# Two engines' loops turned, bank jobs of even steps moved, and their row maxima transposed before they are split

### Which function is being tuned?

```python
def attention(x, qkv_w, proj_w, pe_w):          # 4 heads, key 16, n = 1024 positions
    qkv = conv1x1(x, qkv_w).reshape(b, 4, 2 * 16 + 32, n)
    q, k, v = jnp.split(qkv, [16, 32], axis=2)
    attn = softmax(einsum('bhdn,bhdm->bhnm', q, k) * SCALE, axis=-1)
    out = einsum('bhdj,bhij->bhdi', v, attn)
    return conv1x1(out + dwconv3x3(v, pe_w), proj_w)
...
for i in range(3):
    bf = bf + attention(bf, qkv_w[i], proj_w[i], pe_w[i])
    bf = bf + fmffn(bf, ...)     # fc1 (340), gelu, 4x4 rfft2 * cw, irfft2, fc2
```

### What does the change do?

ScalarE's loop begins at place 31 of the odd step and VectorE's at place 52 of it, with the odd step cut in two there; the other engines' loops stay. In even steps the qk, proj, v, transpose and fc1 jobs get other places. Also in even steps the negated row maxima are turned by TensorE as they are, in float32, and VectorE splits them in the bank on 16 partitions, writing bf16 parts to a piece of the tile `rest`, from which the DMA takes them.

```diff
@@ -685,6 +685,7 @@
 SUM_LAG = 2
 SPLIT_LAG = 2
 UNIT_LEAD = 8
+ACT_TURN, DVE_TURN = 31, 52
 def unit_at(place):
@@ -700,15 +701,15 @@
 DONE_AT = 1
 SPLIT_AT, INVERT_AT = 23, 25
-QK_AT = [[(0, 3), (3, 3)], [(0, 3), (2, 3)]]
-PROJ_AT = [[(1, 3), (2, 3)], [(1, 3), (2, 1)]]
+QK_AT = [[(0, 0), (1, 1)], [(0, 3), (2, 3)]]
+PROJ_AT = [[(2, 2), (3, 0)], [(1, 3), (2, 1)]]
 ROWS_AT, INV_AT = [(6, 1), (14, 1)], [(6, 3), (14, 3)]
-V_AT = [[(12, 2), (12, 3)], [(12, 2), (13, 2)]]
-V_T_AT = [[(13, 1), (13, 3)], [(15, 0), (15, 2)]]
-FC1_AT = [[(5, 1), (5, 3), (7, 3), (8, 3), (10, 3), (11, 3)],
+V_AT = [[(12, 2), (12, 2)], [(12, 2), (13, 2)]]
+V_T_AT = [[(13, 0), (13, 2)], [(15, 0), (15, 2)]]
+FC1_AT = [[(7, 1), (7, 2), (9, 0), (9, 2), (11, 3), (12, 0)],
           [(7, 0), (7, 1), (10, 0), (10, 3), (11, 0), (11, 2)]]
 GELU_AT = [(12, 1), (12, 1)]
@@ -790,6 +791,9 @@
     bank = ps(st, "bank", [P, HALF])
     bank16 = bank[:].bitcast(BF16)
+    turned = bank[0:UNITS, 0:P]
+    rows_e = rest[0:UNITS, 0:3 * P // 2].bitcast(BF16).rearrange("a (s n) -> a s n", s=3)
     x1_buf = [t[:].rearrange("p h n -> p (h n)").bitcast(F32).rearrange("p (t n) -> p t n", t=CT)
               for t in (*q_st, *k_st)]
@@ -859,7 +863,7 @@
             return 2 * j + 1 + n
         return per[kind] * (j + {"proj": -1, "qk": 2, "v": 1, "vt": 1}[kind]) + n
-    def run(eng, step, leave=None):
+    def run(eng, step, leave=None, turn=0):
@@ -867,9 +871,20 @@
         step(-1, -1, 1, False, False, True, True, False)
         step(0, 0, 0, True, False, True, True, False)
         step(1, 0, 1, True, True, True, True, False)
-        with eng.Fori(1, PAIRS - 1) as q:
-            step(2 * q, q, 0, True, True, True, True, True)
-            step(2 * q + 1, q, 1, True, True, True, True, True)
+        if turn:
+            step(2, 1, 0, True, True, True, True, True)
+            step(3, 1, 1, True, True, True, True, True, hi=turn)
+            with eng.Fori(1, PAIRS - 2) as q:
+                step(2 * q + 1, q, 1, True, True, True, True, True, lo=turn)
+                step(2 * q + 2, q + 1, 0, True, True, True, True, True)
+                step(2 * q + 3, q + 1, 1, True, True, True, True, True, hi=turn)
+            q = PAIRS - 2
+            step(2 * q + 1, q, 1, True, True, True, True, True, lo=turn)
+        else:
+            with eng.Fori(1, PAIRS - 1) as q:
+                step(2 * q, q, 0, True, True, True, True, True)
+                step(2 * q + 1, q, 1, True, True, True, True, True)
         q = PAIRS - 1
         step(2 * q, q, 0, True, True, True, False, True)
         step(2 * q + 1, q, 1, True, True, False, False, True)
@@ -921,7 +936,10 @@
                 at, half = slice(HALF * hf, HALF * hf + HALF), 2 * k + hf
                 sp.wait_ge(used["rows"], half + 1)
-                sp.dma_start(rows_d[hf].rearrange("s (a n) -> (s a) n", n=P), rows_t[:]).then_inc(rows_out, 16)
+                if hf != u:
+                    sp.dma_start(rows_d[hf].rearrange("s (a n) -> a s n", n=P), rows_e).then_inc(rows_out, 16)
+                else:
+                    sp.dma_start(rows_d[hf].rearrange("s (a n) -> (s a) n", n=P), rows_t[:]).then_inc(rows_out, 16)
                 sp.wait_ge(rows_out, 16 * half + 16)
                 sp.dma_start(q_st[u][KQ:KS, :, at],
                              rows_d[hf].rearrange("s (h n) -> s h n", h=HEADS)).then_inc(rows_in[hf], 16)
@@ -1180,10 +1198,12 @@
                     nc.scalar.activation(hid[rows, t, :], hid[rows, t, :], ACT.Gelu,
                                          bias=b_fc1[rows, t:t + 1]).then_inc(gelu_done, 1)
-            def step(j, q, s, attn, post, prep, early, ffn):
+            def step(j, q, s, attn, post, prep, early, ffn, lo=0, hi=CHUNKS * HEADS):
                 for c in range(CHUNKS):
                     hf, m = divmod(c, NT)
                     for h in range(HEADS):
+                        if not lo <= HEADS * c + h < hi:
+                            continue
                         if attn:
                             i = HEADS * c + h
                             if h == 0:
@@ -1220,7 +1240,7 @@
                         nc.scalar.activation(y_buf[2 * (i % 2) + n // 2][:, HALF * (n % 2):HALF * (n % 2) + HALF],
                                              y_ps[n], ACT.Silu).then_inc(y_ready, 1)
-            run(act, step, leave)
+            run(act, step, leave, turn=ACT_TURN)
         @block.vector
         def _(dve):
@@ -1240,6 +1260,9 @@
                     else:
                         dve.wait_ge(split_step, step)
+                    if n == 0:
+                        wait_from(dve, rows_out, 16 * (2 * j + 1))
                     dve.wait_ge(full["qk"], 2 * k + (n + 1))
                     nc.vector.tensor_scalar(parts[:, 0, at], bank[:], ROOT_SCALE, None,
                                             ALU.mult).then_inc(split_step, 1)
@@ -1338,6 +1361,15 @@
                     last = nc.vector.tensor_copy(v_t[(s + 1) % 2][:, 4 * n:4 * n + 4, :],
                                                  bank[:].rearrange("p (m c) -> p m c", m=4))
+                elif kind == "rows" and s == 0:
+                    nc.vector.tensor_copy(rows_e[:, 0, :], turned).then_inc(max_split, 1)
+                    dve.wait_ge(max_split, 4 * c + 1)
+                    nc.vector.tensor_tensor(turned, turned, rows_e[:, 0, :], ALU.subtract).then_inc(max_split, 1)
+                    dve.wait_ge(max_split, 4 * c + 2)
+                    nc.vector.tensor_copy(rows_e[:, 1, :], turned).then_inc(max_split, 2)
+                    dve.wait_ge(max_split, 4 * c + 4)
+                    last = nc.vector.tensor_tensor(rows_e[:, 2, :], turned, rows_e[:, 1, :], ALU.subtract)
                 elif kind == "rows":
                     last = nc.vector.tensor_copy(rows_t[:], bank16[0:3 * UNITS, 0:P])
                 elif kind == "inv":
@@ -1359,17 +1391,19 @@
                         last = nc.vector.tensor_copy(y, bank[:])
                 last.then_inc(used[kind], 1)
-            def step(j, q, s, attn, post, prep, early, ffn):
+            def step(j, q, s, attn, post, prep, early, ffn, lo=0, hi=CHUNKS * HEADS):
                 jobs = bank_jobs(s, attn, post, prep, early, ffn)
                 for c in range(CHUNKS):
                     hf, m = divmod(c, NT)
                     for h in range(HEADS):
+                        if not lo <= HEADS * c + h < hi:
+                            continue
                         place = HEADS * m + h
                         ahead, unit = unit_at(place) or (0, 0)
                         if ahead and (prep if hf + ahead > 1 else attn):
                             maximum(2 * j + hf + ahead, (hf + ahead) % 2, unit)
                         if prep if hf else attn:
-                            if place == SPLIT_AT:
+                            if place == SPLIT_AT and s:
                                 split_maxima(2 * j + 1 + hf, 1 - hf)
                             if place == INVERT_AT:
                                 invert_sums(2 * j + 1 + hf, 1 - hf)
@@ -1393,7 +1427,7 @@
                         last = nc.vector.tensor_tensor(x1_buf[i][:, t], x1_buf[i][:, t], y_buf[2 * (i % 2) + t], ALU.add)
                     last.then_inc(sum_done, 1)
-            run(dve, step, leave)
+            run(dve, step, leave, turn=DVE_TURN)
         @block.tensor
         def _(pe):
@@ -1429,6 +1463,9 @@
                     for m in range(4):
                         last = nc.tensor.transpose(bank[:, P * m:P * m + P],
                                                    v[:, P * (4 * n + m):P * (4 * n + m) + P], ident[:])
+                elif kind == "rows" and s == 0:
+                    pe.wait_ge(max_ready, UNITS * (2 * j + n) + 2 * UNITS)
+                    last = nc.tensor.transpose(turned, neg_max[:, 1 - n], ident[:])
                 elif kind == "rows":
                     pe.wait_ge(max_split, 4 * (2 * j + 1 + n) + 4)
                     last = nc.tensor.transpose(bank16[0:6 * UNITS, 0:P],
```

### What did one profiled run look like?

The page is one execution under the profiler, slowest core; times in us unless marked ns, Lnnn a source line. Parts: engine busy times, 40 slices in busy tenths (PEclk is TensorE's granted clock), DMA queues, the critical chain, the costliest instruction groups (busy, mean ns, idle before and its releaser), DMA issues.

```text
span 4947.6 us, 70526 instructions
## 1 busy us (share of the span) xinstructions
PE 4194.0 (85%) x17522; PEld 1494.0 (30%) x17522; DVE 3821.2 (77%) x4911; ACT 3719.8 (75%) x6655; POOL 2379.4 (48%) x3621
## 2 busy tenths in 40 slices
PE   3798788888898888889889888988988888898887
PEld 1233222332232233223323322322332332233234
DVE  7895487878888887887888788787878878787732
ACT  1221398888888888888888888888888888888842
POOL 6300005436544743654574365456437445643754
PEclk9898799999999999999999999999999999999988
DMA  5324323112121211222122121211312121121135
GB/s 208 138 116 176 92 48 65 34 28 43 27 46 27 39 35 25 48 52 40 33 35 38 24 46 27 40 33 32 67 26 46 27 39 33 25 46 26 21 143 201
DMA packets 128912, 283.50 MB, mean 57 GB/s; under 512 B 31088, under 2 KB 37744, under 8 KB 121712
## 3 DMA queue, kind: packets, MB, share of 16 engines
q1 hardware_dynamic: 128624, 280.95, 23.6%
HBM read 189.76 MB, written 91.10 MB: 57 GB/s over the span
## 4 chain that ended last, share of the span: by engine, by line
PE 39%; issue 19%; DVE 16%; ACT 10%; POOL 3%; DVEq 1%; ACTq 1%; DMA 0%; POOLq 0%; SPq 0%
PE pv_ps L1501 9%; PE bank L1469 8%; PE max_ps L1516 8%; PE s_ps L1487 7%; DVE neg_max L1270 6%; ACT max_ps L1203 5%; ACT prob L1193 3%; DVE att L1308 2%; PE bank L1451 2%; PE bank L1423 2%; DVE hid L1351 1%; PE bank L1443 1%; ACT hid L1180 1%; POOL z L1098 1%; DVE max_rest L1278 1%
## 5 line engine op out<-in xcount | busy, mean ns | idle before, releaser
L1270 DVE TENSOR_REDUCE neg_max<-max_ps 128x1 f32<-128x1024 f32 x1536 | 1868.4, 1217 | 449.2 <-PE max_ps L1516 401.4
L1193 ACT ACTIVATE prob<-s_ps 128x512 f32<-128x512 f32 x3072 | 1761.2, 614 | 527.9 <-PE s_ps L1487 480.4
L1203 ACT ACTIVATE max_ps<-max_ps,neg_max 128x1024 f32<-128x1024 f32 x1536 | 1696.1, 1104 | 86.0 <-DVE neg_max L1270 84.1
L1487 PE MATMUL s_ps<-q_st,k_st 99*128 99x512 bf16 x3072 | 1219.3, 401 | 111.1 <-ACT prob L1193 101.2
L1516 PE MATMUL max_ps<-k_st,q_st 96*128 96x512 bf16 x3072 | 981.2, 403 | 237.5 <-ACT max_ps L1203 210.4
L1501 PE MATMUL pv_ps<-prob,v_t 128*32 128x512 f32 x6144 | 877.4, 645 | 1.0 <-ACT prob L1193 1.0
L1098 POOL TENSOR_TENSOR z<-tmp 128x256 f32<-128x256 f32 x144 | 101.0, 727 | 1453.0 <-DVE tmp L1359 1451.2
L1487 PEld LDWEIGHTS s_ps<-q_st,k_st 99*128 99x128 bf16 x3072 | 302.4, 99 | 1145.8 <-ACT prob L1193 890.9
L1046 POOL TENSOR_TENSOR tmp<-hid 128x512 f32<-128x512 f32 (+1 forms) x288 | 324.6, 1180 | 592.1 <-ACT hid L1180 577.7
L1308 DVE SCALAR_TENSOR_TENSOR att<-v,w_pe,att 128x496 f32<-128x496 f32 (+3 forms) x768 | 592.0, 771 | 0.1
L1469 PE MATMUL bank<-z,w_fc 128*128 128x256 f32 (+3 forms) x2304 | 516.4, 359 | 46.9 <-DVE v L1336 24.8
(11 more groups left out here) (125 smaller groups left out, 3842.4 us busy)
## 6 DMA issues: line engine op xcount, KB each, us to landing
parts_scratch<-parts SPq DMA_DIRECT2D x48, 768.0 KB, 3.6
q_st<-parts_scratch SPq DMA_DIRECT2D x288, 128.0 KB, 6.8
k_st<-parts_scratch SPq DMA_DIRECT2D x288, 128.0 KB, 7.2
xa<-in_x SPq DMA_DIRECT2D x32, 1024.0 KB, 7.8
norm<-inv_scratch SPq DMA_DIRECT2D x384, 64.0 KB, 2.0
x_scratch<-xa SPq DMA_DIRECT2D x16, 1024.0 KB, 4.1
x<-x_scratch SPq DMA_DIRECT2D x12, 1024.0 KB, 5.5
fc_freq_scratch<-fc_f SPq DMA_DIRECT2D x3, 3072.0 KB, 9.8
```

The costliest lines, as they stand in the source:

```text
L1193: nc.scalar.activation(prob[c % 2][:, h, :], s_ps[i % 2][:], ACT.Exp).then_inc(prob_ready, 1)
L1203: nc.scalar.activation(max_ps[unit % 2][:], max_ps[unit % 2][:], ACT.Exp, bias=neg_max[:, odd, unit:unit + 1], accum_out=row_sum[:, odd, u ...
L1270: nc.vector.tensor_reduce(neg_max[:, odd, unit:unit + 1], max_ps[unit % 2][:], op=ALU.max, axis=AX.X, negate=True).then_inc(max_ready, 1)
L1487: nc.tensor.matmul(s_ps[i % 2][:], k_st[u][0:KS, h, P * m:P * m + P], q_st[u][0:KS, h, HALF * hf:HALF * hf + HALF], start=True, stop=True) ...
```

### How long did it take before?

| what | us |
|---|---|
| median of 3 runs | 4956.64 (4952.65 to 4961.54) |
| profiled execution | 4949.37, its span 4947.6 |
| TensorE busy | 4194.0 (85%) |
| VectorE busy | 3821.2 (77%) |
| ScalarE busy | 3719.8 (75%) |
| GpSimd busy | 2379.4 (48%) |
| row maxima (VectorE, L1270) | 1868.4 in 1536 |
| exponentials of scores (ScalarE, L1193) | 1761.2 in 3072 |
| row sums (ScalarE, L1203) | 1696.1 in 1536 |

### What was expected?

It took hand-overs and VectorE stretches in the attention loop, with VectorE and ScalarE about 85% busy, to set the time. 4957 less 20 (loops' begin) and 28 (split), moved jobs zero, gave about 4909, stated as 4912 us; range 4870 to 4955.

### Did it help?

New time over old: 0.996, so close to no change.

The changed kernel took 4941.24 us (median of 8 runs, 4930.73 to 4945.09); the kernel before, run beside it, 4955.61 us (8 runs). The ratio is 0.996, with a 95% interval of 0.9951 to 0.997: faster by about 14 us, where 45 were forecast.

What follows compares the result with a forecast made beforehand.

Steps and rivals of the forecast that it cites:

- The loops' begin was to give 20 us: Loop turns of VectorE and ScalarE: their 1.9 us stop shrinks, half returns at the new places; about 20 us less.
- The way to the other side: Three engines' stops paid one after another: 1.9 us more per turn, 42 us, less split gain; about 4989 us; slower 0.16.
- The split was to give 28 us: Row maxima of even steps: splitting in the bank saves 1.85 us per step, 42 us over 23, 28 us on the path.
- forecast 1.1: Four split operations of an even step's row maxima: about 1.1 us in the bank, against 2.43 us on 128 partitions.
- factor of two thirds on the path: Split in even steps: two thirds of the 42 us saved lies on the path, so 28 us.
- The moved jobs were counted as zero: Bank jobs of even steps: spread VectorE's copies but crowd two value jobs and the last fc1 copy; zero gain.

### Why the prediction had the sign and not the size

The main cause: the change is a gain of about 64 us, the split and the moved jobs, of which the turned loops take 51.5 back. With all loops beginning at one place, and the rest as changed, the kernel took 4889.74 us; as changed, 4941.24 us; before, 4955.61 us.

- *The loops' begin was to give 20 us.* This is the step that failed, in its sign. It said that the shared stop of 1.9 us per turn would shrink and half of it come back at places where TensorE has bank jobs to do. The stop did leave the old place, but VectorE's came back whole at place 52: 2.61 us of idle with the product ready, behind which ScalarE stood 1.67 us and TensorE 1.94 us. VectorE's new begin alone cost 31.7 us, ScalarE's 19.8. TensorE's bank jobs did not hide VectorE's stop: the fc2 products run ahead of it, and VectorE waits for their end and only then comes to its loop's end. In every turn one instruction packet falls into that stop, and with the loops back it is gone from there. And the old place gave nothing for it in the changed kernel, in the mean: 1.72 us per turn less there, 1.78 us more in the 16 places behind it. The moved jobs had put TensorE's first qk product into the shared stop, so that TensorE did not reach this product earlier for the turned loops (2.32 against 2.34 us behind the same row maximum), and the longer 16 places came chiefly in turns with a lowered clock (23.76 us at 0.93 and 21.84 at 1.0; with the loops back 21.14 at 0.92 and 21.03 at 1.0).
- *The way to the other side: the stops paid one after the other at three places, 42 us more.* This was the mechanism at the two new places, 31.7 and 19.8 us; at the old one, where of the three only TensorE's loop still begins, TensorE shows 0.24 us of idle. The turned loops alone, in the kernel before, took 4984.43 us, 30.9 us more.
- *The split was to give 28 us.* The mechanism was right, and so were its durations: 1.10 us for the four operations, forecast 1.1. The size depends on what stands beside it: 62.8 us by itself, 28.4 us when taken out of the changed kernel. The forecast's factor of two thirds on the path was too low for the split alone: VectorE spent 2.2 us less per even step, where 1.85 were forecast, and the turn became 2.56 us shorter. Two things can have added to it, and no run parts them: the waits of TensorE's weight loads for split maxima fell from 95.8 to 19.9 us over the 19 turns, and the granted clock rose. In even places 0 to 16, where no maxima are split, the time fell by 0.7 us per turn with a clock of 0.975 for 0.91.
- *The moved jobs were counted as zero.* Beside the split that is what was measured, 4892.06 against 4889.74 us; by themselves they gave 29.5 us. They and the split relieve the same stretch of the even step, which is an inference from the sum, not a thing shown by a run.
- *The clock.* TensorE's mean granted clock rose from 0.934 to 0.956 with the change, and is 0.957 with the loops back. So its mean does not account for the 51.5 us, though turns in which it fell paid more at the old begin with the loops turned, as said above. With the jobs alone it was 0.953, with the split alone 0.947, with the turned loops alone 0.931: the rise came with the jobs and the split. What part it has in their gain was not separated from the schedule's.

That the time fell at all, as forecast, is luck: a term with the wrong sign was outweighed by one that was too small. Split and jobs gave 64 us for the 28 counted, the loops took 51.5 where 20 were to be gained.

The Trainium skill, page "Runtime: NRT & Kernel Launch", section "Instruction fetch mechanics", says that a taken branch to a page of instructions that is not at hand stalls the engine until it is fetched. The trace agrees as far as it goes: the stop moves with VectorE's loop's begin from run to run, and a packet of the instruction queue moves with it, in 19 of 19 turns. The packet is over 0.98 us into the stop at the latest, though, and the stop lasts 2.40 to 2.62 us; what fills the rest is not shown.

### What carries over to other kernels?

Where engines pass each other units through two buffers, try first to let their loops begin at one place: here stops that coincided were paid once at most, and stops at separate places one after the other, 51.5 us in all. Ask also whether another part of the same change already fills the stop, as the moved qk product did here. An idle engine can hide a stop only if it reaches its branch before the wait; VectorE reached it behind a wait of 5.76 us, and a begin ahead of that wait was not tried. And price two changes that relieve the same stretch together, for their single gains do not add up (62.8 and 29.5 us made 63.8).

### What was not expected of the hardware?

- A loop's begin is not the same for all engines: VectorE stood about 1.9 us at the shared place and 2.4 to 2.6 us behind the fc2 copy, ScalarE about 1.8 us at the shared place and 1.0 us in the middle of the odd step, while TensorE, whose loop begins at the old place too, shows 0.24 us of idle there in the kernel after.
- Small VectorE operations with all operands in SBUF ran from 165 to 1137 ns while GpSimd worked, those that read the bank from 215 to 288. Where no GpSimd instruction overlapped them, in 19 of the 75 splits, the first took 166 to 176 ns. The shape differs too, 128x16 against 16x128, and no run parts it from the place of the operands. The Trainium skill, page "SBUF — State Buffer", section "Who interferes with whom", says that VectorE shares a pair of ports with GpSimd, which operations with at most one SBUF input outside the two-port modes do not need. The new operations have at most one input in SBUF, and their even times agree; of the old ones the two subtractions have two and agree as well. That the old casts, with one input, ran in such a mode is shown by no run.
